# Three attention cores each joined with the stage behind them in one block, and the bias columns written later

### What does this kernel compute?

```python
x = x + _L0_attn_ref(_layernorm(x), ...)      # 16 heads of 16, causal, then @ Wo.T        -> core0, out0
x = x + _L0_xattn_ref(_layernorm(x), ctx, ctx, mask, ...)  # masked, then @ Wo + bo       -> core1, route
x = x + _L0_ffn_ref(_layernorm(x), ...)       # top-1 of 8 experts, weighted by a gate      -> route, experts
x = x + _L1_attn_ref(_layernorm(x), ...)      # running mean, norm, FFN, norm               -> retention
x = x + _L1_xattn_ref(_layernorm(x), ctx, ctx, ...)        # no mask, then @ W_O + b_O     -> core2, bit
x = x + _L1_ffn_ref(_layernorm(x), weight)    # quantised activations and weights          -> bit
# attention: softmax(q @ k.T * scale) @ v per head
# _L1_ffn: w_scale = mean(|w|) + 1e-8; a_scale = max(|x|, axis=-1) + 1e-8
#          y = (round(x / a_scale * 127) @ clip(round(w / w_scale), -1, 1).T) * w_scale * a_scale / 127
```

### What was edited?

Each core and the stage behind it share one block. The stage is a class with its own banks of semaphores and tiles on the other side of SBUF; its weights are loaded and its constants made within the core, the bias is added to x there by GpSimd, four buffers in place of two hold attention, and the loads of batches 0 to 6 are issued between the core's last transfers. TensorE and VectorE go on to the stage when their own part of the core is done. The loops of the stages over batches are unrolled. In the route stage the copies of the normalised rows are issued by ScalarE, and all the experts' second weights by SyncE behind the last attention load. The bias columns are written from ScalarE's queue behind the first core.

```diff
+    k.columns_in = columns
     k.columns = {name: nc.dram_tensor(f"columns_{name}", [2, D], F32, kind="Internal").ap() for name in columns}
...
-            for name, src in columns.items():
-                sp.dma_start(k.columns[name].rearrange("s (g p) -> (s g) p", p=P), src.rearrange("p j -> j p"), allow_slow_non_contiguous=True
-                             ).then_inc(k.columns_kept, 16)
...
+        stage = follow()
+        attn_out = stage.out
+        k.joins += 1
...
+        def load_attn(b):
+            for q in range(QUADS):
+                sp.wait_ge(s_store[b % 2][q], b // 2 * 16 + 16)
+            attn_out.load(sp, b)
...
+        def sp_batch(it, par, nth, left=2):
...
+                quads(nth, par, p)
+                if left == 0:
+                    load_attn(p)
...
+                sp.wait_ge(k.cleared, k.joins)
+                stage.load_weights(sp)
...
+                pool.sem_inc(k.cleared, 1)
...
+                        if p == QUADS - 1 and attn_out.b_out is not None:
+                            if first:
+                                pool.wait_ge(attn_out.s_w, attn_out.w_all)
+                            attn_out.add_bias(pool, nth, par)
...
+                stage.constants(pool)
...
+            ph.ctx.close()
+            stage.place()
+            @block.sync
+            def _(sp):
+                for pair in ALLX:
+                    sp.wait_ge(s_t[pair], (B - 1) * STEPS)
+                sp_batch(B // 2 - 1, 1, B - 1, left=0)
+                for p in range(3):
+                    quads(B, 0, p)
+                    load_attn(QUADS + p)
+                if clear:
+                    sp.wait_ge(s_clear, B * 16)
+                load_attn(B - 1)
+                sp.sem_inc(k.left, 1)
+            @block.gpsimd
+            def _(pool):
+                normalise(B - 1, 1, 2)
+                stage.power(pool, 0)
+                normalise(B - 1, 1, 3)
+            stage.emit(block, dict(plain=(s_max, B * UNITS), maxima=(s_mc, B * QUADS), quads=(s_out, B * QUADS),
+                                   stacks=[(s_t[pair], (B - 1) * STEPS) for pair in ALLX]))
+        stage.ph.ctx.close()
...
+ATTN_BUFS = 4
...
+    def load(self, eng, b):
+        buf = b % ATTN_BUFS
+        if b >= ATTN_BUFS:
+            eng.wait_ge(self.s_y[b % 2], (b - ATTN_BUFS) // 2 * TB + TB)
         for c in range(KC):
-            eng.dma_start(self.atT[par][:, c, :], self.k.attn[ds(b, 1), QUADS // KC * c:QUADS // KC * (c + 1)]
-                          .rearrange("b q (j w) t -> b q j w t", w=VW)[:, :, :, 0:HD, :].rearrange("b q j w t -> (b q j) w t")).then_inc(self.s_at[par], 16)
...
+    def products(self, pe, b):
+        pe.wait_ge(self.s_at[b % ATTN_BUFS], (b // ATTN_BUFS + 1) * 16 * KC)
+        if b >= 2:
+            pe.wait_ge(self.s_x[b % 2], b // 2 * TB)
...
+class OutputStage:
+    def __init__(self, k, tag, w_out):
+        self.k, self.nc = k, k.nc
+        self.ph = Phase(k, tag, "right")
+        self.out = Output(self.ph, w_out, None)
+        self.out.atT = [self.ph.sb(f"atT{j}", [P, KC, N]) for j in range(ATTN_BUFS)]
+    def load_weights(self, sp):
+        self.out.load_weights(sp)
+    def constants(self, pool):
+        pass
+    def power(self, pool, b):
+        pass
+    def place(self):
+        self.out.y_bank = self.ph.banks()[0:4]
+    def emit(self, block, core):
+        k, nc, ph, out = self.k, self.nc, self.ph, self.out
+        @block.gpsimd
+        def _(pool):
+            pool.wait_ge(k.left, 4 * k.joins)
+            ph.clear_others(pool)
+        @block.tensor
+        def _(pe):
+            pe.wait_ge(k.cleared, k.joins)
+            pe.wait_ge(*core["plain"])
+            pe.wait_ge(*core["maxima"])
+            pe.sem_inc(k.left, 1)
+            pe.wait_ge(out.s_w, out.w_all)
+            for b in range(B):
+                out.products(pe, b)
+        @block.scalar
+        def _(act):
+            act.sem_inc(k.left, 1)
+            for name, src in k.columns_in.items():
+                act.dma_start(k.columns[name].rearrange("s (g p) -> (s g) p", p=P), src.rearrange("p j -> j p"), allow_slow_non_contiguous=True
+                              ).then_inc(k.columns_kept, 16)
+        @block.vector
+        def _(dve):
+            dve.wait_ge(k.cleared, k.joins)
+            dve.sem_inc(k.left, 1)
+            for b in range(B):
+                out.sums(dve, b)
...
+class RouteStage:
+    def __init__(self, k, moe, w_out, b_out, wr, br, w2):
+        nc, ph = k.nc, Phase(k, "route", "right")
...
+    def emit(self, block, core):
+        @block.gpsimd
+        def _(pool):
+            for b in range(1, B):
+                self.power(pool, b)
+            pool.wait_ge(k.left, 4 * k.joins)
...
+        @block.tensor
+        def _(pe):
+            pe.wait_ge(k.cleared, k.joins)
+            pe.wait_ge(*core["plain"])
+            pe.wait_ge(*core["maxima"])
+            pe.wait_ge(attn_out.s_w, attn_out.w_all)
+            attn_out.products(pe, 0)
+            attn_out.products(pe, 1)
+            pe.wait_ge(*core["quads"])
...
+        @block.scalar
+        def _(act):
+            for done in core["stacks"]:
+                act.wait_ge(*done)
+            act.wait_ge(k.cleared, k.joins)
+            act.sem_inc(k.left, 1)
+            for it, par, b, first, left in unrolled(act):
...
+class BitStage:
...
+        @block.gpsimd
+        def _(pool):
+            for b in range(1, B):
+                self.power(pool, b)
+
+        @block.tensor
+        def _(pe):
+            pe.wait_ge(k.cleared, k.joins)
+            pe.wait_ge(*core["plain"])
+            pe.wait_ge(*core["maxima"])
+            pe.wait_ge(attn_out.s_w, attn_out.w_all)
+            attn_out.products(pe, 0)
+            pe.wait_ge(s_c, 2)
+
...
-        phase_core(k, "core0", 1.0, causal=True)
-        phase_output(k, "out0", a["wo0"])
...
-        phase_core(k, "core2", HD ** -0.5)
-        phase_bitlinear(k, a["bit_w"], a["wo2"], a["bo2"], out)
+        phase_core(k, "core2", HD ** -0.5, lambda: BitStage(k, a["bit_w"], a["wo2"], a["bo2"], out))
```

More of the change, by code:

```diff
@@ L143, in wait_apart, with unrolled @@
     eng.sem_inc(ph.sem("waits_passed"), 1)
+def unrolled(eng):
+    for b in range(B):
+        yield b // 2, b % 2, b, b == 0, min(2, B - 1 - b)
 def before(pair, it, par, each):
@@ L670, in phase_core @@
         o_bank = p_ctx.enter_context(nc.psum_tensor(f"{tag}_o", [P, N], F32))
-        qs, ks = ph.two("qs", [P, H, N], BF16), ph.two("ks", [P, H, N], BF16)
+        (qs0, ks0), (qs1, ks1) = ([ph.sb(f"{x}{p}", [P, H, N], BF16) for x in ("qs", "ks")] for p in ALLX)
+        qs, ks = [qs0, qs1], [ks0, ks1]
         vs = ph.two("vs", [P, TB, H * VW])
@@ new lines, in sp_batch @@
+        def sp_batch(it, par, nth, left=2):
+            if mask is not None and left == 2:
+                sp.wait_ge(s_addq[par], it + 1)
+                sp.wait_ge(s_onek[par], it + 1)
+                load_mask(nth + 2, par)
+            if clear:
+                sp.dma_start(k.slots_in.rearrange("(j p) d -> p j d", p=P)[:, ds(nth * group, group), :],
+                             zero[:, :].rearrange("p (a d) -> p a d", a=1).broadcast_to((P, group, D))).then_inc(s_clear, 16)
+            for p in range(QUADS):
+                quads(nth, par, p)
+                if left == 0:
+                    load_attn(p)
+                if p == 2 and left == 2:
+                    sp.wait_ge(s_t[1], nth * STEPS + STEPS // 2)
+                    load_half(0, nth + 2, par)
+            if left == 2:
+                sp.wait_ge(s_t[1], nth * STEPS + STEPS)
+                load_half(1, nth + 2, par)
+                wait_apart(ph, sp, s_pv[1], nth * (STEPS // 2) + STEPS // 2)
+                load_values(nth + 2, par)
@@ L774, in quads @@
[L774 to L804, removed]
@@ L817, in _ @@
                 load_values(1, 1)
+                sp.wait_ge(k.cleared, k.joins)
+                stage.load_weights(sp)
                 if clear:
                     sp.wait_ge(s_zero, 1)
-                batch(0, 0, 0)
-                batch(0, 1, 1)
+                sp_batch(0, 0, 0)
+                sp_batch(0, 1, 1)
                 with sp.Fori(1, B // 2 - 1) as it:
                     for par in ALLX:
[L824 to L833, removed]
+                        sp_batch(it, par, it * 2 + par)
+                sp_batch(B // 2 - 1, 0, B - 2, left=1)
             @block.gpsimd
@@ new lines, in _ @@
+        @block.tensor
[7 more added lines that the diff above has]
+            pe.wait_ge(*core["quads"])
+            pe.sem_inc(k.left, 1)
+            pe.wait_ge(s_w, 32)
+            for it, par, b, first, left in unrolled(pe):
+                if left and not first:
+                    attn_out.products(pe, b + 1)
+                pe.wait_ge(s_xn[par], it * TB + TB)
+                pe.wait_ge(*before(s_xT, it, par, KC))
+                for c in range(KC):
+                    for i in range(TB):
```

(148 more changed lines are left out.)

569 lines of the change are left out of this document (184 added, 385 removed).

### What does the profiler show before the change?

One profiled execution on the slowest core, in us unless ns is written; L12 is line 12 of the kernel. 1 busy time (PEld: TensorE's weight loads), 2 busy tenths in 40 slices (PEclk: granted clock), 3 DMA queues, 4 the chain that ended last, 5 costly groups with the idle time before them and its releaser, 6 DMA issues. The chain is left out here.

```text
span 2824.5 us, 44961 instructions
## 1 busy us (share of the span) xinstructions
PE 2296.0 (81%) x12452; PEld 1206.4 (43%) x12453; DVE 1539.2 (54%) x4210; ACT 1244.7 (44%) x1912; POOL 740.6 (26%) x898
## 2 busy tenths in 40 slices
PE   5968879848769999996809999489996789999834
PEld 2423434425513333331608999256664422222223
DVE  4756657615457776771620000246635578878557
ACT  3644546513626665663103333123324647767700
POOL 3541212212442222211440000354433511111122
PEclk9978999978969999998859999699998879999966
DMA  4457565423773554532555555210003765545222
GB/s 91 148 160 149 131 150 127 109 83 127 261 151 90 127 123 110 121 97 67 158 186 197 186 180 171 71 38 0 0 0 130 250 133 133 121 118 136 70 75 66
DMA packets 222552, 341.84 MB, mean 121 GB/s; under 512 B 44460, under 2 KB 144300, under 8 KB 214188
## 3 DMA queue, kind: packets, MB, share of 16 engines
q1 hardware_dynamic: 188700, 267.89, 35.5%
q10 hardware_dynamic: 30608, 63.58, 7.0%
q0 software_dynamic: 3072, 8.39, 0.9%
HBM read 226.03 MB, written 111.81 MB: 120 GB/s over the span
## 5 line engine op out<-in xcount | busy, mean ns | idle before, releaser
L1085 ACT ACTIVATE core_probs<-core_t 128x1024 f32<-128x1024 f32 (+3 forms) x768 | 684.5, 915 | 439.0 <-PE core_t L1007 190.8
L965 PE MATMUL core_s<-core_ks,core_qs 96*128 96x512 bf16 (+3 forms) x1536 | 513.9, 374 | 113.0 <-DMA core_ks<-qk_split 60.6
L1004 PE MATMUL core_t<-core_qs,core_ks 99*128 99x512 bf16 (+3 forms) x1536 | 485.0, 361 | 32.3 <-DMA core_qs<-core_maxrow 31.0
L1149 DVE CUSTOM_DVE_ANT_0 core_scratch<-core_s,core_add_q 128x512 f32<-128x512 f32 x512 | 341.6, 690 | 159.9 <-PE core_s L965 136.3
L965 PEld LDWEIGHTS core_s<-core_ks,core_qs 96*128 96x128 bf16 x1536 | 147.1, 99 | 545.1 <-DVE core_rowmax L1149 240.2
L991 PE MATMUL core_o<-core_probs,core_vs 128*32 128x512 f32 (+3 forms) x3072 | 372.5, 557 | 1.0 <-ACT core_probs L1085 0.9
L1152 DVE TENSOR_REDUCE core_rowmax<-core_s 128x1 f32<-128x512 f32 x512 | 324.8, 682 | 71.7 <-PE core_s L965 64.7
L1149 DVE CUSTOM_DVE_ANT_0 core_scratch<-core_s,core_ahead_q 128x128 f32<-128x128 f32 (+3 forms) x512 | 236.5, 487 | 119.4 <-PE core_s L965 102.4
L874 POOL CAST core_maxpart<-core_rowmax 128x16 bf16<-128x16 f32 x96 | 18.9, 196 | 903.7 <-issue 392.8
L1004 PEld LDWEIGHTS core_t<-core_qs,core_ks 99*128 99x128 bf16 x1536 | 147.8, 99 | 162.3 <-issue 40.0
L1007 PE MATMUL core_t<-core_one_k,core_neg_ident 128*128 128x512 bf16 x512 | 196.0, 383 | 0.0
(11 more groups left out here) (223 smaller groups left out, 3206.2 us busy)
## 6 DMA issues: line engine op xcount, KB each, us to landing
moe_w1t<-in_moe_w ACTq DMA_DIRECT2D x39, 1024.0 KB, 4.9
qk_split<-proj_parts SPq DMA_DIRECT2D x96, 384.0 KB, 2.7
v_heads<-proj_v SPq DMA_DIRECT2D x24, 1024.0 KB, 5.0
core_vs<-v_heads SPq DMA_DIRECT2D x24, 1024.0 KB, 11.1
core_over<-attn_recips SPq DMA_DIRECT2D x96, 256.0 KB
attn_turned<-core_turned SPq DMA_DIRECT2D x96, 256.0 KB, 7.4
core_qs<-qk_split SPq DMA_DIRECT2D x42, 384.0 KB, 5.5
core_ks<-qk_split SPq DMA_DIRECT2D x42, 384.0 KB, 8.5
```

What stands on the lines that cost most here:

```text
L965: nc.tensor.matmul(s_bank[slot_of(u) % RING_BANKS][:, 0:n], qs[par][0:SROWS, h, i * P:(i + 1) * P], ks[par][0:SROWS, h, 0:n], start=True, ...
L1004: last = nc.tensor.matmul(out, ks[par][0:MROWS, h, kt * P:(kt + 1) * P], qs[par][0:MROWS, h, c0:N], start=True, stop=not masked)
L1085: nc.scalar.activation(probs[s % 2][:, 2 * pair:2 * pair + 2, c0:N], t_bank[pair][:, :, c0:N], ACT.Exp, scale=scale).then_inc(s_exp[pair], 1)
L1149: nc.vector.tensor_tensor_reduce(out=scratch[slot_of(u) % RING_BANKS][:, 0:n], in0=bank[:, 0:n], in1=add, scale=1.0, scalar=-3.0e38, op0=A ...
```

### How fast was the old version?

| what | before |
|---|---|
| median of three runs | 2817.84 us (2811.43 to 2824.08) |
| the profiled execution | 2826.22 us |
| its span | 2824.5 us |
| TensorE busy | 2296.0 us (81%) |
| VectorE busy | 1539.2 us (54%) |
| ScalarE busy | 1244.7 us (44%) |
| GpSimd busy | 740.6 us (26%) |
| granted TensorE clock, mean of the span | 0.899 |

### What happened to the run time?

Change in run time: -3.2%.

The changed kernel takes 2728.66 us (median of four runs, 2726.13 to 2730.56) against 2818.88 us before in the same comparison: a ratio of 0.9682 with a 95% interval of 0.9664 to 0.9699. It is faster by 90 us. The forecast was 2708 us, with 2680 to 2740.

The account below looks back on a forecast made before the run. The prediction took latencies between stages to bound five places, with VectorE pacing both later loops. Savings of 12 + 33 + 42 + 38 = 125 us, against 15 us of costs, gave 2708 us, with 2680 to 2740 holding 8 times in 10.

Parts of the forecast that it names:

- The two later boundaries: Behind the masked core and the last core: first normalisation predicted 27 us and 29 us earlier, following GpSimd's multiply.
- The start: Before the first block ends: moving the bias columns' transposing copies away from SyncE was to save 12 us.
- where nothing waits for them: Behind the first core, on ScalarE's queue: the bias columns' copies were claimed to hold nothing up.
- the 33 that were forecast: Behind the first core, in out0: 33 us saved by loading and mostly summing seven batches under the core's tail.
- What is left behind the last store: Behind the first core: only batch 7's load, products and sums were to remain, about 14 us instead of 50.
- the pace of both loops: Route and last stage: VectorE sets the pace; without GpSimd's additions six or seven batches gain 1.5 us, some 9 a stage.
- The 6 us for attention: Routing stage: prefetched attention was to save some 6 us of stalls.
- The 15 us of costs: Bias additions inside two cores, loads among the core's last transfers and longer unrolled code: 15 us taken off the gain.
- the 125: Whole kernel, savings before costs: 12 at the start, 33 behind the first core, 42 in routing, 38 in the last stage.

### Why was the prediction right on the whole, and which of its terms were not?

**The main cause of the 90 us is that the first batches of each joined stage run under the tail of the core ahead of it.** That tail is a chain of small transfers, about 8.8 us for each of the last quads of heads, in which TensorE and ScalarE have nothing to do, and VectorE only inverts a small tile (0.25 us) for each quad. With the whole change kept and only the attention loads put behind the core's last store (and GpSimd's first power behind its last multiply), the kernel took 2799.85 us, a ratio of 0.9915 to the kernel before instead of 0.9682: 66 us of the 90 went. There the first normalisation of the routing stage came 36.1 us after ScalarE's last eviction of the core; in the changed kernel it comes after 9.4 us, in the kernel before after 37.5. What that run kept over the kernel before is, in its trace, mainly a first matmul 15.9 us earlier and 7 us in the two loops that normalise.

**The two later boundaries were sized right.** The forecast read that the first normalisation needs only GpSimd's multiply of the third quad and a power, and took 27 and 29 us; between the traces the stretches gave 28.1 and 25.7 us.

**The start gave a little more than forecast, and the step that followed it was wrong.** Taking the bias columns out of the first block was to save 12 us, and the first TensorE matmul came 16.0 us earlier (17.85 for 33.87). The forecast then said that they go behind the first core, "where nothing waits for them". Their own completion is indeed not waited for, but they hold up the transfers that are. In the changed kernel one multiply of that tail follows the other by 23.1 us where it was 8.8; the columns were issued at 563.48 us, within this gap, and for about 8 us of it the DMA engines moved 0 to 23 GB/s. The columns are on ScalarE's queue and the delayed transfers on SyncE's. With the columns written at the start again and all else kept, the tail took 26.8 us instead of 40.2 and the kernel 0.9669 of the time before, the same as the whole change within the intervals. So the late columns gain nothing that these runs can measure: some 13 us of the gain at the start are given back in the tail.

Four runs and the kernel before put a price on each part of core0's tail, from ScalarE's last eviction to GpSimd's last multiply:

| in core0's tail | us |
|---|---|
| neither (the kernel before) | 21.4 |
| attention loads alone (columns at the start; columns early in core0) | 26.8; 27.2 |
| columns alone (loads behind the last store) | 35.2 |
| both (the whole change) | 40.2 |

The loads cost 5 to 6 us, the columns 13 to 14, and they add up. This is why joining out0 gave 16.8 us and not the 33 that were forecast: the work behind the last store did shrink from 48.9 to 13.3 us, but the last store came 1.7 us later than before although the core had ended 17.1 us sooner. The forecast had taken off 3 us here for the loads and nothing for the columns.

**What is left behind the last store was sized right with the wrong content.** The forecast had batch 7's load, products and sums there, some 14 us. The trace has the loads of batches 6 and 7 and the products and sums of batches 5 to 7 there, and they took 13.3 us. The load of batch 6 is issued right behind the core's last store. The sums could not begin earlier than 588.83 us, since VectorE first has the core's last quad to invert, and the products wait for the sums. That the number agrees is luck.

The Trainium skill, DMA: Bandwidth & Descriptors, Rules for kernel authors, says that a strided last dimension is lowered to one descriptor for each element; the trace agrees, with 1032 packets of next to no bytes on ScalarE's queue where the two sets have 1024 elements. The same page of the Trainium skill, Issuing engines are not separate DMA queues, says that transfers started by different engines run on the same 16 DMA engines; the 21.78 us for which GpSimd waited on SyncE's transfers agree with it.

**VectorE was taken for the pace of both loops, and that was half wrong.** The forecast saw four normalising operations take 3.00 us beside GpSimd's bias additions and 1.38 without, and counted 9 us for each stage, with 6 more in routing for attention that is there in time. The operations did fall to 1.38 us (1.45 in one round of sixteen), but the loops gave 2.1 us in routing (where 15 were forecast) and 5.3 in the last stage (where 9 were). In routing TensorE sets the pace by its order of instructions: transposes, ScalarE's copy, logits, products of the next batch, 7.56 us a round, or 9.24 when the products took 5.39 us and not 3.70. To take 15 us off a loop of 60.9 us with seven rounds asks for 6.6 us a round, less than TensorE needs. The six later rounds gained 5.5 us together, and the first lost 3.4: in the changed kernel it takes 11.08 us, because the power of the second batch stands behind the core's last multiply; VectorE waits 6.04 us for it.

The 6 us for attention had no row to stand on: in the kernel before no engine waited for attention from the first normalisation of the routing loop to its last. Its long round (11.66 us) had its logits take 3.58 us and its products 6.44, at a granted clock of 0.50 and 0.56, soon after TensorE had stood idle for 3.84 us; at 1.00 (2.4 GHz) they take 1.95 and 3.70. Nor did the clock hide a gain: over the whole loop of each stage it was the same before and after within 0.01 (0.86 and 0.85 in routing, 0.74 and 0.74 in the last stage).

In the last stage a part of the saved time turned into VectorE's wait for the same products, which took 5.2 to 5.6 us in the rounds with such a wait. With the bias additions alone put back into the stages the loops took 5.9 and 6.7 us longer, so the move is worth 12.6 us in the loops together, and 8 us of the kernel's time by the ratios (0.9712 and 0.9682, whose intervals just overlap).

The Trainium skill, GPSIMD Engine Reference, Specifications, says that GpSimd shares its SBUF interfaces with VectorE and that they contend when VectorE runs in a 2-port mode or has two inputs in SBUF. The 3.00 and 1.38 us of the same four operations agree that they contend; which of the two conditions holds here no run shows.

**The 15 us of costs were too many.** Additions in the cores, loads among the last transfers and the longer code were to cost 15 us. From the last sum of the stage ahead to its last eviction the masked core took 660.2 us before and 659.5 after, with 32 bias additions in it, and 660.0 with the additions taken out again: they fit in GpSimd's idle time. Only the loads in the tail cost, 5 to 6 us at core0; the tails of the two later cores grew by 2.7 and 4.3 us (from 15.4 to 18.1, from 16.8 to 21.1), which the first normalisation behind them does not wait for.

The sum was 125 us less 15, or 110; measured were 90 between the medians and 97 between the two traces. In the traces the terms of the 125 come to 94: out0 gave 16 less than forecast, the loops 17 less, the two boundaries 2 less and the start 4 more. The 15 us of costs came as a gain of 3. The two errors, 31 and 18 us, have opposite signs, and that the total lies so near is in part luck.

### What carries over to other kernels?

The tail of a stage that is a chain of small transfers leaves the engines idle, and the stage behind it can use that time if its buffers, semaphores and instruction streams let it start there. But what is put into the tail shares the DMA engines with the chain: here all the attention loads cost core0's tail 5 to 6 us, and 4 KB moved element by element from another queue cost it 13 to 14. Before a faster operation is counted in a loop, look which engine would wait next: in routing a loop of seven rounds gave 2.1 us where 15 were counted, because TensorE needs 7.56 us a round.

### What did the hardware show that was not expected?

- 4 KB written element by element (1032 packets) held up core0's tail by 13 to 14 us, on another queue than the chain's. Put early into core0, on SyncE's own queue, they took 22.85 us to issue and core0 ended 13.5 us later; at the start the first matmul came at 36.5 us instead of 17.85. None of the three places was free, and the three kernels have ratios of 0.9682, 0.9664 and 0.9669.
- The additions of GpSimd took 0.724 us each inside the cores and 0.768 us (medians) in the stages of the kernel before, most of them beside VectorE's normalising operations, whose own time doubled from 1.38 to 3.00 us for four: nearly all of the contention was paid by VectorE.
